# Packing the queries of an attention stage into contiguous tiles before they are loaded as weights

### What does this kernel compute?

```python
def _L1_conv_ref(x, Wq, bq, Wk, bk, Wv, bv):
    ...
    q = _conv1x1(x, Wq, bq).reshape(b, c, n)
    k = _conv1x1(x, Wk, bk).reshape(b, c, n)
    v = _conv1x1(x, Wv, bv).reshape(b, c, n)
    scores = jnp.einsum('bci,bcj->bij', q, k)
    attn = jax.nn.softmax(scores, axis=-1)
    out = jnp.einsum('bcj,bij->bci', v, attn)
    return out.reshape(b, c, h, w)
```

### What was edited?

A buffer `qu` of two slots is laid where `rsum` of the first attention was. For each chunk from the second on, ScalarE copies the 96 x 384 queries into it in the order tile, query. The copy for chunk 1 stands in the lead, behind the low parts of the projections; that for chunk `n + 2` stands in chunk `n`, after the exponential of key tile 10. TensorE waits for it at a chunk's first unit and loads its units from it. Chunk 0 loads from `qst` as before.

```diff
-COPY_AT, TOQ_AT, BACK_AT = 9, 3, 4
+COPY_AT, PACK_AT, TOQ_AT, BACK_AT = 9, 10, 3, 4
...
+        qu = put("qu", [3 * C, 2, IT, P], F32R, o_r)
...
                 if n and i == 0:
                     projected(CHUNK_NEEDS[n])
+                    pe.wait_ge(S["q_packed"], n)
...
-                mm(ps[:, unit_bank(k), 0:MAXU[u][1]], qst[b][0:96, CH * c + t:CH * (c + 1) + t - 2:IT], kst[b][0:96, MAXU[u][0]:MAXU[u][0] + MAXU[u][1]],
+                queries = qu[:, n % 2, t] if n else qst[b][0:96, CH * c + t:CH * (c + 1) + t - 2:IT]
+                mm(ps[:, unit_bank(k), 0:MAXU[u][1]], queries, kst[b][0:96, MAXU[u][0]:MAXU[u][0] + MAXU[u][1]],
                    start=True, stop=True).then_inc(S["a_mm"], 1)
...
+            def pack_queries(n):
+
+                b, c = divmod(n, NCH)
+                if n >= 3:
+                    act.wait_ge(S["a_mm"], UNITS * (n - 1))
+                act.wait_ge(S["rest_done"], PROJ.index((b, 1, c)) - LOW_ON_DVE + 1)
+                nc.scalar.copy(qu[:, n % 2], qst[b][0:96, CH * c:CH * (c + 1)].rearrange("r (i t) -> r t i", t=IT))\
+                    .then_inc(S["q_packed"], 1)
...
             low_part(8)
             low_part(9)
+            pack_queries(1)
...
                     if j == COPY_AT and n:
                         sums_copy(n - 1)
+                    if j == PACK_AT and n + 2 < NCH * B:
+                        pack_queries(n + 2)
```

More of the change, by code:

```diff
@@ L257, in build @@
             "tr_mm", "tr_copied", "col_part", "col_sum", "pv_mm", "pv_copied", "fin_mm", "x1_ready",
-            "gn1_ready", "rstd1_ready", "g1_ready", "g1_high", "g1_low", "xbv_ready", "proj_mm", "proj_hi", "proj_rest", "proj_done", "rest_done",
+            "gn1_ready", "rstd1_ready", "g1_ready", "g1_high", "g1_low", "xbv_ready", "proj_mm", "proj_hi", "proj_rest", "proj_done", "rest_done", "q_packed",
             "v_mm", "v_copied", "a_mm", "a_max", "m_parts", "m_row", "s_mm", "s_exp", "ex_sum", "ex_sum_dve", "o_mm", "o_copied",
```

### Where does the old version spend its time?

The page is one execution under the profiler, slowest core; times in us unless marked ns, Lnnn a source line. Parts: engine busy times, 40 slices in busy tenths (PEclk is TensorE's granted clock), DMA queues, the critical chain, the costliest instruction groups (busy, mean ns, idle before and its releaser), DMA issues.

```text
span 405.7 us, 7142 instructions
## 1 busy us (share of the span) xinstructions
PE 366.8 (90%) x2414; PEld 279.2 (69%) x2414; DVE 300.2 (74%) x542; ACT 262.7 (65%) x603; POOL 250.5 (62%) x245
## 2 busy tenths in 40 slices
PE   3799997789899999879879999999999999999895
PEld 3687976789897888867447956666566666666542
DVE  4659358988888888879888677677678677768622
ACT  2564657689887788957265466766765665555561
POOL 4153374766667466662320388778778878888951
PEclk9699999999999999989999599999999999999999
DMA  5002510361010000000000000000000000000000
GB/s 145 0 2 31 87 51 0 86 83 43 11 35 19 25 27 25 29 0 2 2 0 0 0 3 2 7 7 0 6 6 7 0 8 6 2 6 7 7 1 10
DMA packets 6899, 7.97 MB, mean 20 GB/s; under 512 B 4240, under 2 KB 4880, under 8 KB 6704
## 3 DMA queue, kind: packets, MB, share of 16 engines
q1 hardware_dynamic: 6720, 7.39, 9.0%
q10 hardware_dynamic: 144, 0.14, 0.1%
HBM read 1.47 MB, written 0.59 MB: 5 GB/s over the span
## 4 chain that ended last, share of the span: by engine, by line
PE 60%; DVE 15%; ACT 9%; POOL 7%; issue 5%; DMA 2%; SPq 0%; DVEq 0%; ACTq 0%; POOLq 0%
PE ps L737 13%; PE ps L787 12%; PE ps L770 8%; PE ps L624 5%; PE ps L653 4%; PE ps L606 4%; POOL rsum L446 4%; POOL prob L421 3%; ACT yt L981 3%; DVE yb L1211 2%; PE ps L747 2%; DVE small L1250 2%; PE ps L756 2%; PE ps L589 2%; PE ps L705 2%
## 5 line engine op out<-in xcount | busy, mean ns | idle before, releaser
L1316 DVE TENSOR_REDUCE small<-ps 128x1 f32<-128x512 f32 (+1 forms) x180 | 107.3, 633 | 39.2 <-PE ps L737 36.7
L1052 ACT ACTIVATE ex<-ps 128x384 f32<-128x384 f32 x216 | 91.1, 492 | 58.2 <-PE ps L770 58.2
L466 POOL TENSOR_TENSOR es<-ex 128x384 f32<-128x384 f32 x69 | 69.5, 1007 | 42.7 <-PE ps L789 23.5
L469 POOL TENSOR_TENSOR es<-es,ex 128x384 f32<-128x384 f32 x69 | 69.5, 1007 | 5.4
L446 POOL TENSOR_TENSOR rsum<-rsum,prob 128x576 f32<-128x576 f32 x36 | 50.7, 1407 | 35.6 <-DVE rsum L1240 35.6
L737 PE MATMUL ps<-kst,qst 96*128 96x512 f32 (+1 forms) x180 | 70.0, 449 | 2.0 <-DVE qst L1309 1.2
L737 PEld LDWEIGHTS ps<-kst,qst 96*128 96x128 f32 x180 | 43.7, 256 | 25.2 <-DVE small L1316 21.2
L770 PE MATMUL ps<-qst,kst 98*128 98x384 f32 x216 | 54.9, 358 | 1.8 <-DMA qst<-small 1.6
L787 PE MATMUL ps<-ex,vst 128*32 128x384 f32 x432 | 53.7, 492 | 0.8 <-issue 0.8
L789 PE MATMUL ps<-es,wts 128*32 128x384 f32 x144 | 53.2, 492 | 0.0
L606 PE MATMUL ps<-yb,gt 120*128 120x120 f32 (+2 forms) x360 | 48.7, 283 | 3.7 <-ACT gt L907 1.4
(11 more groups left out here) (145 smaller groups left out, 585.2 us busy)
## 6 DMA issues: line engine op xcount, KB each, us to landing
prob<-prob SPq DMA_DIRECT2D x12, 252.0 KB, 2.8
mrest<-mst SPq DMA_DIRECT2D x6, 144.0 KB, 5.7
mst<-mst SPq DMA_DIRECT2D x4, 192.0 KB, 4.6
x<-in_x SPq DMA_DIRECT2D x2, 288.0 KB, 4.2
out<-res SPq DMA_DIRECT2D x12, 48.0 KB, 1.5
wts<-in_w SPq DMA_DIRECT2D x1, 512.0 KB, 5.4
wh<-wl SPq DMA_DIRECT2D x4, 108.0 KB, 3.3
qst<-small SPq DMA_DIRECT2D x24, 1.5 KB, 2.0
```

The costliest lines, as they stand in the source:

```text
L466: own(nc.gpsimd.tensor_tensor(v, ex[:, k % EX], ex[:, (k + 1) % EX], ALU.add))
L469: nc.gpsimd.tensor_tensor(v, v, ex[:, (k + 2) % EX], ALU.add).then_inc(S["ex_sum"], 1)
L1052: A(ex[:, k % EX], ps[:, 4 + k % 3, 0:CH], ACT.Exp).then_inc(S["s_exp"], 1)
L1316: V.reduce_max(mx[:, n % 2, t, u:u + 1], ps[:, unit_bank(k), 0:MAXU[u][1]], AX.X).then_inc(S["a_max"], 1)
```

### How long did it take before?

| what | value |
|---|---|
| time, median of 3 runs (lowest to highest) | 407.34 us (406.85 to 409.54) |
| the profiled execution: time, span | 407.47 us, 405.7 us |
| busy over the span: TensorE, its loads, VectorE, ScalarE, GpSimd | 366.8, 279.2, 300.2, 262.7, 250.5 us |
| busy in 285 to 315 us (steady second attention): the same five | 29.45, 19.01, 22.23, 19.50, 24.59 us |
| granted TensorE clock in 285 to 315 us | 1.00 |
| L737, units: 180 loads, 180 matmuls | mean 256 ns, 449 ns |
| L770, scores: 216 loads, 216 matmuls | mean 196 ns, 358 ns |
| L1052, exponential on ScalarE, 216 | mean 492 ns |

### Did it help?

The kernel now needs 0.67% more time.

The changed kernel takes 410.28 us (median of 18 runs, 408.48 to 414.02); the kernel before took 407.31 us in its 18 runs beside it. The ratio is 1.0067, with a 95% interval of 1.0046 to 1.0088, so the change costs 1.9 to 3.6 us. The profiled execution, the fastest of the 18, took 408.48 us, with a span of 406.7 us.

What follows compares the result with a forecast made beforehand. TensorE was taken as the limit of the steady second attention, busy 29.45 of 30 us. From 407.3 us, minus 6 for the loads, plus 3 for the copies, came about 404 us; predicted 404.0, range 399.5 to 408.5.

Steps and rivals of the forecast that it cites:

- That TensorE's stream is the limit and the copy could make it wait: Steady second attention: TensorE busy 29.45 of 30 us, ScalarE 19.50; its in-order stream counts, and whether ScalarE's copy delays it.
- The price of the copies: Ten loop copies on ScalarE, 0.47 to 0.58 us each, ahead of key tile 11's exponential: 0.3 us new wait each, 3 us.
- The 0.2 us of slack: Exponential of key tile 11 ended at 294.85, the third score's load began near 295.08: 0.2 us of a copy costs nothing.
- The saving of the loads: Units' contiguous loads in the second attention: about 0.2 us per two steps, 0.6 per chunk, some 6 over ten to eleven chunks.
- The two exposed loads: Of five units per two steps, the first (behind value sums) and fourth (waiting for VectorE) should save 0.08 us each.
- the hidden ones: The other three units of every two steps hide their loads behind the matmul ahead, but for about 0.02 us.
- The copy in the lead: The one copy placed before the loop, for chunk 1, should cost nearly nothing.
- The strongest way to the other side: Strided copy takes 1 us, TensorE waits 0.8 us ten times, loads bring 4 us: 411 us; slower by over 1%: 0.12.

### Why was the prediction wrong?

It forecast about 404 us, 3 us faster; the kernel came out at 410.28 us, 2.7 us slower by the ratio and 3.0 us by the medians, and beyond the range's 408.5. Both terms of the sum failed in size: 6 us saved by the loads and 3 us paid for the copies. The main cause: the copy on ScalarE stands just ahead of an exponential that TensorE's next score waits for. With the copies alone and the loads left strided, a chunk took 0.51 us longer, and the contiguous loads alone save only 0.255 us per chunk. Moved two key tiles ahead into idle time of ScalarE, the same copy left the chunks at the pace of the kernel without it (115.03 us for eight, against 114.92). With these sizes the forecast's own sum gives 407.3 - 2.8 + 5.1 = 409.6 us: of the 5.3 us between that and its 404.3, 3.2 us are the loads and 2.1 us the copies. The 0.7 us that are left to 410.28 are not located.

**That TensorE's stream is the limit and the copy could make it wait.** Right, and the wait fell on the score named: the third load after the copy is held 0.55 us for exponential 11.

**The price of the copies, 0.3 us in each of ten.** The term was too small, because the copy's length was. It was put at 0.47 to 0.58 us, like ScalarE's other passes of 384 columns; those read their input in order. This one reads every third element and took 0.717 us; with its read made contiguous it took 0.514 us. The 0.2 us of slack was read rightly from the timeline: a copy of 0.514 us cost 0.31 us per chunk and one of 0.717 us cost 0.51. Ten copies cost about 5.1 us, not 3. The same stride was moved from one engine to another and paid again there: 0.717 against 0.514 us in the copy, where the load had paid 252 against 188 ns. The Trainium skill says on the page "Advanced Engine Details and Errata", in the section on SBUF cachelines, that SBUF is read in lines of 16 bytes and that at least two accesses must hit a line to hide the memory's latency. At a step of 12 bytes two of every three lines give only one element, and the traces agree in that the strided read is the slower one in both places; that the lines are the reason is not tested by a run here.

**The saving of the loads, 0.2 us per two steps, 0.6 us per chunk, some 6 us in all.** The other term was more than twice too large: 0.255 us in each of eleven chunks is 2.8 us. The timeline of the kernel before has the first and the fourth unit of two steps, the single unit behind them with its load, the first unit of the next two steps, and a fourth unit later in the chunks:

```profile
287.61 0.25 PEld L737 LDWEIGHTS ps<-kst,qst 96*128 96x128 f32 x1 [0.62 <-DVE small L1316]
...
288.95 0.25 PEld L737 LDWEIGHTS ps<-kst,qst 96*128 96x128 f32 x1 [0.16 <-DVE small L1316]
...
290.50 0.25 PEld L737 LDWEIGHTS ps<-kst,qst 96*128 96x128 f32 x1
290.67 0.40 PE L737 MATMUL ps<-kst,qst 96*128 96x512 f32 x1
...
292.43 0.25 PEld L737 LDWEIGHTS ps<-kst,qst 96*128 96x128 f32 x1 [0.62 <-DVE small L1316]
...
303.99 0.25 PEld L737 LDWEIGHTS ps<-kst,qst 96*128 96x128 f32 x1 [0.15 <-DVE small L1316]
```

and the same in the changed kernel, with the third score behind that later unit:

```profile
287.04 0.19 PEld L741 LDWEIGHTS ps<-kst,qu 96*128 96x128 f32 x1 [0.62 <-DVE small L1332]
...
288.32 0.19 PEld L741 LDWEIGHTS ps<-kst,qu 96*128 96x128 f32 x1 [0.22 <-DVE small L1332]
...
289.82 0.19 PEld L741 LDWEIGHTS ps<-kst,qu 96*128 96x128 f32 x1
289.99 0.40 PE L741 MATMUL ps<-kst,qu 96*128 96x512 f32 x1
...
291.75 0.19 PEld L741 LDWEIGHTS ps<-kst,qu 96*128 96x128 f32 x1 [0.62 <-DVE small L1332]
...
303.56 0.19 PEld L741 LDWEIGHTS ps<-kst,qu 96*128 96x128 f32 x1 [0.22 <-DVE small L1332]
...
304.30 0.19 PEld L774 LDWEIGHTS ps<-qst,kst 98*128 98x128 f32 x1 [0.20 <-ACT ex L1066]
```

Two steps went from 4.82 to 4.71 us: 0.11 us. The two exposed loads brought it, 0.06 us for the first unit and 0.05 us for the fourth (the forecast had 0.08 each), and the hidden ones nothing. The single unit starts 0.17 us after its load with either kernel, so what stands ahead of it sets that, not the load. What the second and third unit gained went into the fourth unit's wait for VectorE, 0.22 us in place of 0.16.

The fourth unit's share is not always kept either, which the forecast had not foreseen. Later in the chunks, at 304 us, the third score behind it is held 0.20 us for an exponential on ScalarE, before and after: its load starts 0.74 us after the fourth unit's in both kernels (303.99 to 304.73 before, 303.56 to 304.30 after), and these two steps, first unit to first unit, went from 4.13 to 4.06 us only. In a chunk's last pair the fourth unit's share is lost too: with the contiguous loads alone, the next unit came at most 0.01 us earlier for it. So three pairs at 0.11 us would save 0.33 us per chunk, and 0.255 us was measured. In time, the loads alone brought 405.48 us, 1.7 us less, with an interval of the ratio that reaches 1.0000.

**The copy in the lead, nearly free.** Borne out as far as one trace shows: it ran from 218.50 for 0.71 us in the changed kernel, and ScalarE still sat idle 1.58 us before its next work.

**The strongest way to the other side.** It named both failures, a copy lengthened by its strided read and a smaller saving because units then wait for VectorE, for 411 us. That wait is seen, beside the one for ScalarE. Its sizes, a copy of 1 us and a wait of 0.8 us, were beyond the measured 0.717 and 0.51, and its saving of 4 us beyond the 2.8; that its total came near is partly luck, since the two errors offset each other. It was held to be unlikely, since the copy had been priced from passes of another access pattern.

### What carries over to other kernels?

Packing an operand takes its stride off one engine and puts it on another: price the copy from an instruction that reads with that stride. Then ask what in program order stands behind the copy; what it costs is its length less the slack there, and with the copy in an idle gap of 1.05 us two key tiles earlier that cost was gone from the chunks. That the whole kernel gets faster that way isn't shown: it took 407.89 us, against 407.22 before. A load that hides behind the matmul ahead of it saves nothing when it gets shorter: count only those that the stream is seen to wait for, and ask of each what the stream waits for next.

### What did the runs show beside this?

The granted clock at the handover between the attentions differs from trace to trace, and what it costs can be as large as the change's effect. In the trace with the contiguous loads alone a unit at 211.88 us already lasts 0.78 us:

```profile
211.88 0.78 PE L738 MATMUL ps<-kst,qst 96*128 96x512 f32 x1
```

The kernel before has the same unit at 212.15 us with 0.56 us. Up to there the two kernels are alike instruction for instruction; the first changed load comes after 224 us. From 210 to 220 us the granted clock was 0.66 in the trace with the contiguous loads, a good part of the stretch at 1.2 GHz, and 1.00 in the kernel before, all of it at 2.4 GHz. In the 10 us ahead of that TensorE was busy 8.55 and 8.77 us, at a clock of 1.00 in both. So the changed loads can't have caused this fall, which stands ahead of them. A stretch at the full clock, cut out between two marks, showed a quarter of a microsecond per chunk plainly, while the first store of these nine fell anywhere from 252.54 to 256.01 us in these traces.
